# Fourier attention: a two-batch loop becomes a fully unrolled pipeline with five batches in flight

## The chip, the cores and the metric

The program runs on one core of a Trainium2 chip. The metric is the device time of one execution in microseconds (us), and a comparison takes the median of several executions.

## What is computed

The reference is a small decoder over x of 16 batches, 100 tokens and 512 features: Fourier attention, attention over a context, a mixture of experts, a recurrence, a masked attention and a routed block, each one followed by a residual addition and a layer norm. Only the first of the six is touched. The input file shows its weights (W_q, W_kv and W_o, each 512 x 512). What the kernel computes from them, for each batch b of X[100, 512]:

```
q = X Wq',  kv = X Wkv'                  W' = W with the Fourier matrix folded in, per head of 32
q, kv scaled to unit length in each head
c = running sum of kv over the tokens    (a product with a triangle of ones)
v = q * c as complex numbers             (per head: 16 + 16 numbers)
X = layer_norm(X + v Wo')                Wo' = W_o with the inverse Fourier matrix folded in
```

## The kernel before, in words

`build` (L2391) runs six stages one after the other. Between two stages it clears the semaphores of the stage and meets at a barrier of all engines (L2417, L2418), so nothing of a later stage overlaps with an earlier one. X (tokens on partitions) and XT (features on partitions) stay in SBUF between the stages. All arithmetic is in float32, and the profile records one matmul with 512 columns as two PE instructions.

The Fourier stage is `stage_fft_attention` (L80). SP first loads three weights of 1 MB each, the Fourier matrices, the triangle and the identity (L116 to L121). PE waits for all seven of these transfers (L131). It then folds the Fourier matrix into the weights with 32 matmuls of 128 columns (L138) and 4 of 512 (L144), through two PSUM banks that ACT alone copies out (L188, L193).

After the folding comes a hardware loop (`Fori`) of 8 trips. A trip handles two batches, called par 0 and par 1, and every engine walks through the same list of phases, in each for par 0 and then for par 1:

- PE turns x (4 transposes, L154); ACT copies the result out to xbT (L200)
- PE projects: 4 matmuls of 512 columns with wq_f and 4 with wkv_f (L160); ACT squares both (L203); DVE sums the squares per head (L225); ACT forms the inverse root (L54, L58); DVE scales kn and qn (L229, L231)
- PE makes the running sum, one matmul with tri (L164); DVE multiplies the complex numbers (L239 to L245) into val
- PE turns val (L168); ACT copies it out (L209); PE multiplies by wo_f, 4 matmuls (L173)
- DVE adds x and takes the statistics (L248 to L251); POOL takes the inverse root of the variance (L271, L272); DVE scales (L254) into y
- PE turns y (L178); ACT copies it to XT (L213); POOL copies y to X (L275)

Each batch of a trip owns four PSUM banks, `bank(par, n)`. SP fetches the next two batches of x into xb only when the X and XT of the two batches before are saved (L125 to L127); that order is made by the semaphores s_xsaved and s_xTsaved. The stage that follows, the context attention, is unrolled, with its own pipeline written out by hand, and begins with loads of three weights of 1 MB (L331) for which its PE waits.

Of the kernel before, what the change touches and what calls it, by code (L numbers as in the profile page):

```python
# [6 lines left out]
ALU = mybir.AluOpType  # L7
ACT = mybir.ActivationFunctionType
AX = mybir.AxisListType
# [4 lines left out]
B = 16  # L14
T = 100
D = 512
P = 128
C = D // P
# [61 lines left out]
def stage_fft_attention(g):  # L80


    nc, PS, X, XT = g.nc, g.PS, g.X, g.XT
    with ExitStack() as st:
# [5 lines left out]
        xb = sb("xb", [T, 2, D])  # L90
        xbT = sb("xbT", [P, 2, C, T])
# [3 lines left out]
        straight, cross = sb("straight", [T, 2, D]), sb("cross", [T, 2, D])  # L95
        val = sb("val", [T, 2, D])
        valT = sb("valT", [P, 2, C, T])
        y = sb("y", [T, 2, D])
        stats = sb("stats", [T, 2, 8])
        s_w, s_fold, s_foldc = sem("weights_in"), sem("folded"), sem("fold_copied")  # L100
        s_xb = [sem("x_in_even"), sem("x_in_odd")]
        s_xT, s_xTc = sem("xT_psum"), sem("xT_copied")
        s_qk, s_sq, s_ss, s_rn, s_kn = sem("qk_psum"), sem("squares"), sem("head_sums"), sem("head_norms"), sem("kn_ready")
        s_cum, s_val, s_vT, s_vTc, s_o = sem("cumsum_psum"), sem("val_ready"), sem("valT_psum"), sem("valT_copied"), sem("o_psum")
        s_var, s_rstd, s_new, s_nT, s_xsaved, s_xTsaved = (sem("var_ready"), sem("rstd_ready"), sem("x_new"), sem("newT_psum"),
                                                          sem("x_saved"), sem("xT_saved"))
        s_dve = sem("dve_chain")
        s_pool = sem("pool_chain")
        block = st.enter_context(nc.Block())

        def bank(par, n):
            return PS[:, 4 * par + n, :]

        @block.sync
        def _(eng):
            for dst, src in ((wq_in, "L0_attn_W_q"), (wkv_in, "L0_attn_W_kv"), (wo_in, "L0_attn_W_o")):  # L116
                eng.dma_start(dst[:, :, :], g.d[src].rearrange("p (c n) -> p c n", c=C)).then_inc(s_w, 16)
            eng.dma_start(dft[:, :], g.d["dft"]).then_inc(s_w, 16)
            eng.dma_start(idft[:, :], g.d["idft"]).then_inc(s_w, 16)
            eng.dma_start(tri[:, :], g.d["tri"]).then_inc(s_w, 16)  # L120
            eng.dma_start(g.ident[:, :], g.d["ident"]).then_inc(s_w, 16)  # L121
            with eng.Fori(0, PAIRS) as it:
                for par in range(2):

                    eng.wait_ge(s_xsaved, it * 2 + par + 1)  # L125
                    eng.wait_ge(s_xTsaved, it * 2 + par + 1)
                    eng.dma_start(xb[:, par, :], g.d["x"][bass.ds(it * 2 * T + par * T, T), :]).then_inc(s_xb[par], 16)  # L127

        @block.tensor
        def _(eng):  # L130
            eng.wait_ge(s_w, 16 * 7)  # L131
            n = 0
            for w_in in (wq_in, wkv_in):
                for m in range(C):
                    if n >= 2:
                        eng.wait_ge(s_foldc, n - 1)
                    for c in range(C):
                        mm = eng.matmul(PS[:, n % 2, c * P:(c + 1) * P], w_in[:, m, c * P:(c + 1) * P], dft[:, :],  # L138
                                        start=True, stop=True)
                    mm.then_inc(s_fold, 1)  # L140
                    n += 1
            for m in range(C):
                eng.wait_ge(s_foldc, n - 1)
                eng.matmul(PS[:, n % 2, :], idft[:, :], wo_in[:, m, :], start=True, stop=True).then_inc(s_fold, 1)  # L144
                n += 1
            eng.wait_ge(s_foldc, n)
            with eng.Fori(0, PAIRS) as it:
                def nth(par):
                    return it * 2 + par + 1
                for par in range(2):  # L150
                    eng.wait_ge(s_xb[par], 16 * (it + 1))
                    eng.wait_ge(s_xTsaved, nth(par))
                    for c in range(C):
                        mm = eng.transpose(bank(par, 3)[:, c * T:(c + 1) * T], xb[:, par, c * P:(c + 1) * P], g.ident[0:T, 0:T])  # L154
                    mm.then_inc(s_xT, 1)
                for par in range(2):
                    eng.wait_ge(s_xTc, nth(par))
                    for n, w in ((0, wq_f), (1, wkv_f)):
                        for c in range(C):
                            mm = eng.matmul(bank(par, n)[0:T, :], xbT[:, par, c, :], w[:, c, :], start=c == 0, stop=c == C - 1)  # L160
                    mm.then_inc(s_qk, 1)
                for par in range(2):
                    eng.wait_ge(s_kn, nth(par))
                    eng.matmul(bank(par, 2)[0:T, :], tri[:, :], kn[:, par, :], start=True, stop=True).then_inc(s_cum, 1)  # L164
                for par in range(2):
                    eng.wait_ge(s_val, nth(par))
                    for c in range(C):
                        mm = eng.transpose(bank(par, 0)[:, c * T:(c + 1) * T], val[:, par, c * P:(c + 1) * P], g.ident[0:T, 0:T])  # L168
                    mm.then_inc(s_vT, 1)
                for par in range(2):  # L170
                    eng.wait_ge(s_vTc, nth(par))
                    for c in range(C):
                        mm = eng.matmul(bank(par, 1)[0:T, :], valT[:, par, c, :], wo_f[:, c, :], start=c == 0, stop=c == C - 1)  # L173
                    mm.then_inc(s_o, 1)
                for par in range(2):
                    eng.wait_ge(s_new, nth(par))
                    for c in range(C):
                        mm = eng.transpose(bank(par, 2)[:, c * T:(c + 1) * T], y[:, par, c * P:(c + 1) * P], g.ident[0:T, 0:T])  # L178
                    mm.then_inc(s_nT, 1)

        @block.scalar
        def _(eng):
            eng.preload_act_table_set("natural_log_exp_and_others")
            n = 0
            for w_f in (wq_f, wkv_f):
                for m in range(C):
                    eng.wait_ge(s_fold, n + 1)
                    eng.activation(w_f[:, :, m * P:(m + 1) * P], PS[:, n % 2, :].rearrange("p (c n) -> p c n", c=C),  # L188
                                   ACT.Copy).then_inc(s_foldc, 1)
                    n += 1  # L190
            for m in range(C):
                eng.wait_ge(s_fold, n + 1)
                eng.activation(wo_f[:, m, :], PS[:, n % 2, :], ACT.Copy).then_inc(s_foldc, 1)  # L193
                n += 1
            with eng.Fori(0, PAIRS) as it:
                def nth(par):
                    return it * 2 + par + 1
                for par in range(2):
                    eng.wait_ge(s_xT, nth(par))
                    eng.activation(xbT[:, par, :, :].rearrange("p c t -> p (c t)"), bank(par, 3)[:, 0:C * T], ACT.Copy).then_inc(s_xTc, 1)  # L200
                for par in range(2):
                    eng.wait_ge(s_qk, nth(par))
                    eng.activation(sq[:, par, :, :], PS[0:T, 4 * par:4 * par + 2, :], ACT.Square).then_inc(s_sq, 1)  # L203
                for par in range(2):
                    eng.wait_ge(s_ss, nth(par))
                    inv_sqrt(eng, ss[:, par, :, :], ss[:, par, :, :]).then_inc(s_rn, 1)
                for par in range(2):
                    eng.wait_ge(s_vT, nth(par))
                    eng.activation(valT[:, par, :, :].rearrange("p c t -> p (c t)"), bank(par, 0)[:, 0:C * T], ACT.Copy).then_inc(s_vTc, 1)  # L209
                for par in range(2):  # L210
                    b = it * 2 + par
                    eng.wait_ge(s_nT, nth(par))
                    eng.activation(XT[:, :, bass.ds(b * T, T)], bank(par, 2)[:, 0:C * T].rearrange("p (c t) -> p c t", c=C),  # L213
                                   ACT.Copy).then_inc(s_xTsaved, 1)

        @block.vector
        def _(eng):
            ch = Chain(eng, s_dve)
            with eng.Fori(0, PAIRS) as it:
                def nth(par):  # L220
                    return it * 2 + par + 1
                ch.loop(it, 14)
                for par in range(2):
                    eng.wait_ge(s_sq, nth(par))
                    eng.tensor_reduce(ss[:, par, :, :], sq[:, par, :, :].rearrange("p a (h j) -> p a h j", j=32), AX.X, ALU.add).then_inc(s_ss, 1)  # L225
# [32 lines left out]
        def _(eng):  # L258
# [5 lines left out]
            with eng.Fori(0, PAIRS) as it:  # L264
                def nth(par):
                    return it * 2 + par + 1
# [2256 lines left out]
```

## Time and profile before

| what | us |
|---|---|
| median of 3 runs (3582.85 to 3592.49) | 3590.12 |
| the profiled execution | 3594.24 |
| its span, first to last instruction | 3592.1 |
| Fourier stage, first instruction to the last save of XT | 375.9 |
| of it: before the first transpose of x | 26.8 |

The span is what the trace sees; the profiled execution's own time has 2.1 us around it. Columns of a row of the timeline are the start, the duration, engine, line, operation and tiles, the count of merged instructions, and in brackets how long the engine was idle before and who ended that. A matmul's recorded duration includes the time of its results to arrive, so the distance between starts, not the duration, is what one matmul costs in a dense row.

### The profile page before, as it was taken

How to read it: one execution, taken by the hardware profiler on the slowest of the kernel's cores; microseconds unless marked ns; L12 is line 12 of the kernel's file. 1: busy time of each engine (PE TensorE's matmuls, PEld its weight loads, DVE VectorE, ACT ScalarE, POOL GpSimd, SP SyncE). 2: the span in 40 equal slices, each digit the busy share in tenths (PEclk: the TensorE clock that was granted, in tenths of full speed). 3: DMA queues.
4: the chain of work that ended last, by engine and by line, in shares of the span. 5: the costliest groups of instructions: out<-in, count | busy, mean ns of one | idle time of the engine just before them, and what ended most of it. 6: DMA issues, size and time to landing. Idle time of an engine off the chain costs nothing. (4 is left out here: it accounts for less than half of the span.)

```text
span 3592.1 us, 58637 instructions
## 1 busy us (share of the span) xinstructions
PE 3127.7 (87%) x25074; PEld 1907.1 (53%) x25074; DVE 1157.3 (32%) x2403; ACT 850.3 (24%) x1655; POOL 473.4 (13%) x717
## 2 busy tenths in 40 slices
PE   6777689999998999999968999999599999938685
PEld 3223345555554467776645676666355555517461
DVE  2333112222223111101124655556314444463314
ACT  2111234444442011111112232222122222201210
POOL 0000000000001501111122222233100000000001
PEclk9777799999999999999987888788699999967696
DMA  1000102111001655555531000000200000030211
GB/s 47 9 9 9 67 24 71 48 48 41 18 15 38 186 170 188 188 188 180 177 85 72 2 2 2 2 2 2 75 17 26 18 26 26 10 154 7 88 47 37
DMA packets 56189, 217.62 MB, mean 61 GB/s; under 512 B 8396, under 2 KB 9717, under 8 KB 43141
## 3 DMA queue, kind: packets, MB, share of 16 engines
q1 hardware_dynamic: 44132, 190.75, 14.7%
q0 software_dynamic: 11808, 23.26, 3.5%
q8 instruction: 193, 3.16, 0.4%
q14 instruction: 56, 0.45, 0.0%
HBM read 170.14 MB, written 43.84 MB: 60 GB/s over the span
## 5 line engine op out<-in xcount | busy, mean ns | idle before, releaser
L818 PE MATMUL PS<-moe_rowsT,moe_wg 128*128 128x256 f32 x800 | 182.6, 381 | 28.1 <-issue 28.1
L1022 DVE TENSOR_TENSOR moe_hid<-PS,moe_sg 128x512 f32<-128x512 f32 x50 | 34.6, 691 | 498.0 <-ACT moe_sg L871 498.0
L505 ACT ACTIVATE ca_E<-PS 128x800 f32<-128x800 f32 (+1 forms) x192 | 159.7, 832 | 131.9 <-PE PS L409 129.9
L396 PE MATMUL PS<-ca_wv,ca_ctx 128*128 128x512 f32 (+1 forms) x384 | 188.5, 615 | 0.1
L818 PEld LDWEIGHTS PS<-moe_rowsT,moe_wg 128*128 128x128 f32 x800 | 150.0, 190 | 62.6 <-issue 44.4
L818 PE MATMUL PS<-moe_rowsT,moe_w 128*128 128x256 f32 x800 | 180.8, 379 | 0.0
L1790 PE MATMUL PS<-ma_wv,ma_ctx 128*128 128x512 f32 (+1 forms) x384 | 176.9, 604 | 0.8 <-DVE ma_V L1900 0.8
L830 PE MATMUL PS<-moe_w,moe_hid 128*128 128x512 f32 x400 | 175.8, 592 | 1.5 <-issue 1.5
L377 PE MATMUL PS<-ca_ctx,ca_wk 128*128 128x361 f32 x512 | 172.0, 479 | 2.4 <-DVE ca_QT L533 2.4
L1780 PE MATMUL PS<-ma_ctx,ma_wk 128*128 128x361 f32 x512 | 164.0, 473 | 0.7 <-ACT ma_QT L1857 0.7
L818 PEld LDWEIGHTS PS<-moe_rowsT,moe_w 128*128 128x128 f32 x800 | 152.0, 190 | 20.7
L1870 ACT ACTIVATE ma_E<-PS,ma_shift,ma_scale 128x800 f32<-128x800 f32 (+1 forms) x96 | 97.9, 1019 | 267.4 <-PE PS L1812 265.5
L1084 POOL DMA_INDIRECT homes<-moe_back,moe_goes_ids x50 | 77.5, 1549 | 539.8 <-ACT moe_back L887 539.8
L377 PEld LDWEIGHTS PS<-ca_ctx,ca_wk 128*128 128x128 f32 x512 | 92.2, 189 | 62.3 <-issue 17.7
L1780 PEld LDWEIGHTS PS<-ma_ctx,ma_wk 128*128 128x128 f32 x512 | 94.5, 189 | 56.6 <-issue 2.2
L409 PE MATMUL PS<-ca_qpair,ca_KT 32*128 32x200 f32 (+1 forms) x1536 | 118.4, 378 | 4.9 <-ACT ca_E L505 4.9
L830 PEld LDWEIGHTS PS<-moe_w,moe_hid 128*128 128x128 f32 x400 | 75.9, 190 | 86.8 <-issue 85.5
L871 ACT ACTIVATE moe_sg<-PS 128x512 f32<-128x512 f32 x50 | 29.9, 598 | 335.2 <-PE PS L818 335.2
L1790 PEld LDWEIGHTS PS<-ma_wv,ma_ctx 128*128 128x128 f32 (+1 forms) x384 | 66.7, 183 | 79.0 <-issue 75.6
L423 PEld LDWEIGHTS PS<-ca_E,ca_V 128*32 128x32 f32 (+1 forms) x3072 | 65.0, 110 | 78.2 <-issue 59.2
L1509 DVE SCALAR_TENSOR_TENSOR rec_xf<-PS,rec_cols,rec_xx 128x200 f32<-128x200 f32 x160 | 64.1, 422 | 125.4 <-PE PS L1206 125.2
L545 DVE COPY ca_KT<-PS 128x361 f32<-128x361 f32 x64 | 34.2, 534 | 210.8 <-PE PS L377 210.8
(432 smaller groups left out, 5286.2 us busy)
## 6 DMA issues: line engine op xcount, KB each, us to landing
moe_w<-in_moe_W SPq DMA_DIRECT2D x52, 1024.0 KB, 7.1
moe_wg<-in_moe_Wg SPq DMA_DIRECT2D x26, 1024.0 KB, 4.9
slots<-ca_zero SPq DMA_DIRECT2D x10, 1320.0 KB
moe_rows<-slots SPq DMA_DIRECT2D x25, 528.0 KB, 7.9
ca_ctx<-in_ctxT SPq DMA_DIRECT2D x16, 722.0 KB, 5.2
ma_ctx<-in_ctxT SPq DMA_DIRECT2D x16, 722.0 KB, 4.2
rb_w_a<-in_L_ffn_wq SPq DMA_DIRECT2D x1, 4096.0 KB, 15.1
rb_w_c<-in_L_ffn_wo SPq DMA_DIRECT2D x1, 4096.0 KB
```

The lines of the kernel that those rows point to most:

```text
L377: mm = eng.matmul(PS[:, proj_bank(b, o), 0:S2], wk[:, c, o * P:(o + 1) * P], ctx[:, b % 2, c, :], start=c == 0, stop=c == C - 1)
L396: mm = eng.matmul(PS[0:n, proj_bank(b, 8 + m), :], ctx[:, b % 2, c, at:at + n], wv[:, c, :], start=c == 0, stop=c == C - 1)
L409: mm = eng.matmul(PS[0:n, 4 + r, 0:2 * T], KT[32 * r:32 * r + 32, b % 2, o, at:at + n], qpair[32 * r:32 * r + 32, b % 2, o, :, :].rearrang ...
L423: mm = eng.matmul(PS[32 * j:32 * j + 32, 2, at:at + T], V[0:n, b % 2, m, 8 * o + 4 * part + j, :], E[0:n, o % 2, m, 2 * part + j // 2, T * ...
L505: eng.activation(E[0:n, o % 2, u % 3, :, :], PS[0:n, 4:8, 0:2 * T], ACT.Exp, scale=HEAD_X ** -0.5).then_inc(s_e, 1)
L818: mm = eng.matmul(PS[:, k, o * ROWS:(o + 1) * ROWS], w[:, par, c, h * P:(h + 1) * P], rowsT[:, i % 2, c, :], start=c == 0, stop=c == C - 1)
L830: mm = eng.matmul(PS[:, 4 + h, :], hid[:, i % 2, c, h * P:(h + 1) * P], w2[:, par, c, :], start=c == 0, stop=c == C - 1)
L1084: eng.indirect_dma_start(g.homes[:, :], bass.IndirectOffsetOnAxis(goes_ids[:, i % 2, h:h + 1], 0), back[:, i % 2, h, :], None, compute_op= ...
L1509: eng.scalar_tensor_tensor(xfs[name][:, c, :], PS[:, bank(r), 0:SPAN], cols[:, 1 + f, c:c + 1], xx[:, c, :], ALU.add, ALU.mult).then_inc(s ...
L1780: mm = eng.matmul(PS[:, o % 2, 0:S2], wk[:, c, o * P:(o + 1) * P], ctx[:, b % 2, c, :], start=c == 0, stop=c == C - 1)
L1790: mm = eng.matmul(PS[0:n, (0, 1, 1)[m], :], ctx[:, b % 2, c, at:at + n], wv[:, c, :], start=c == 0, stop=c == C - 1)
L1870: eng.activation(E[0:n, G % 2, m, :, :], PS[0:n, 4:8, 0:2 * T], ACT.Exp, scale=scale[0:n, 3 * b + m:3 * b + m + 1], bias=shift[0:n, 3 * b ...
```

## The change

The loop is written out batch by batch (semaphores now count to constants), and each engine has its own order of steps. In step s PE turns the values of batch s-2, turns x of batch s+1, projects batch s, makes the running sum of batch s-1, does the output product of batch s-2 and turns the new rows of batch s-3. ACT and DVE have lists of the same kind. PSUM banks 0 to 3 hold two pairs of projections, bank 4 (CUM), 5 (OUT) and 6 (VT) have one tile each, and bank 7 (TURN) is shared by the turned x and the turned new rows. The 16 batches of x are loaded straight into X, each with a semaphore of its own and without a wait; xb, y and POOL's copy are gone. The folding uses eight banks, ACT and DVE each copy half of them out, and each weight is waited for by itself. The running sum's chain of semaphores on DVE becomes drains. The core of the diff, new lines only after the loads:

```
-            with eng.Fori(0, PAIRS) as it:
-                for par in range(2):
-                    eng.wait_ge(s_xsaved, it * 2 + par + 1)
-                    eng.wait_ge(s_xTsaved, it * 2 + par + 1)
-                    eng.dma_start(xb[:, par, :], g.d["x"][bass.ds(it * 2 * T + par * T, T), :]).then_inc(s_xb[par], 16)
+            eng.dma_start(g.ident[:, :], g.d["ident"]).then_inc(s_id, 16)
+            eng.dma_start(dft[:, :], g.d["dft"]).then_inc(s_wq, 16)
+            eng.dma_start(wq_in[:, :, :], g.d["L0_attn_W_q"].rearrange("p (c n) -> p c n", c=C)).then_inc(s_wq, 16)
+            eng.dma_start(X[:, 0, :], g.d["x"][0:T, :]).then_inc(s_x[0], 16)
+            eng.dma_start(wkv_in[:, :, :], g.d["L0_attn_W_kv"].rearrange("p (c n) -> p c n", c=C)).then_inc(s_wkv, 16)
+            eng.dma_start(X[:, 1, :], g.d["x"][T:2 * T, :]).then_inc(s_x[1], 16)
+            eng.dma_start(idft[:, :], g.d["idft"]).then_inc(s_wo, 16)
+            eng.dma_start(wo_in[:, :, :], g.d["L0_attn_W_o"].rearrange("p (c n) -> p c n", c=C)).then_inc(s_wo, 16)
+            eng.dma_start(tri[:, :], g.d["tri"]).then_inc(s_tri, 16)
+            for b in range(2, B):
+                eng.dma_start(X[:, b, :], g.d["x"][b * T:(b + 1) * T, :]).then_inc(s_x[b], 16)
...
+            def turn_x(b):
+                eng.wait_ge(s_x[b], 16)
+                if b == 0:
+                    eng.wait_ge(s_id, 16)
+                    eng.wait_ge(s_fold_act, C)
+                    eng.wait_ge(s_fold_dve, C)
+                else:
+                    eng.wait_ge(s_xTc, b)
+                    if b >= 5:
+                        eng.wait_ge(s_xTsaved, b - 4)
...
+            def project(b):
+                par = b % 2
+                eng.wait_ge(s_xTc, b + 1)
+                if b == 0:
+                    eng.wait_ge(s_fold_act, FOLDS // 2)
+                    eng.wait_ge(s_fold_dve, FOLDS // 2)
+                if b >= 2:
+                    eng.wait_ge(s_qn, b - 1)
+                for n, w in ((1, wkv_f), (0, wq_f)):
                     for c in range(C):
+                        mm = eng.matmul(PS[0:T, 2 * par + n, :], xbT[:, par, c * T:(c + 1) * T], w[:, c, :], start=c == 0, stop=c == C - 1)
+                mm.then_inc(s_qk, 1)
+
+            def run_sums(b):
+                if b == 0:
+                    eng.wait_ge(s_tri, 16)
+                else:
+                    eng.wait_ge(s_val, b)
+                eng.wait_ge(s_kn, b + 1)
+                eng.matmul(PS[0:T, CUM, :], tri[:, :], kn[:, b % 2, :], start=True, stop=True).then_inc(s_cum, 1)
...
+            def turn_new(b):
+                eng.wait_ge(s_new, b + 1)
+                eng.wait_ge(s_xTc, min(b + 5, B))
+                if b > 0:
+                    eng.wait_ge(s_xTsaved, b)
...
+            turn_x(0)
+            for s in range(B + 3):
+                if 0 <= s - 2 < B:
+                    turn_val(s - 2)
+                if s + 1 < B:
+                    turn_x(s + 1)
+                if s < B:
+                    project(s)
+                if 0 <= s - 1 < B:
+                    run_sums(s - 1)
+                if 0 <= s - 2 < B:
+                    output(s - 2)
+                if s >= 3:
+                    turn_new(s - 3)
...
+            take_x(0)
+            for s in range(B + 3):
+                if 0 <= s - 2 < B:
+                    take_val(s - 2)
+                if s + 1 < B:
+                    take_x(s + 1)
+                if s < B:
+                    square(s)
+                if s >= 3:
+                    take_new(s - 3)
+                if s < B:
+                    norms(s)
...
+            for s in range(B + 2):
+                if 0 <= s - 1 < B:
+                    values(s - 1)
+                if s < B:
+                    sums(s)
+                if s >= 2:
+                    add(s - 2)
+                if s < B:
+                    normalise(s)
+                if s >= 2:
+                    renew(s - 2)
...
+            for b in range(B):
+                inv_std(eng, g, stats[:, b % 2, 7:8], s_var, b).then_inc(s_rstd, 1)
```

The functions of ACT and DVE hold the same instructions as the phases before: take_x, square, norms, take_val and take_new are L200, L203, L54 and L58, L209 and L213; sums, normalise, values, add and renew are L225, L229 and L231, L239 to L245, L248 to L251 and L254. Each waits for its input, and for the reader of the buffer that it overwrites.

## Rows read from the trace of the kernel before

**Rows 1.** The page: TensorE's granted clock in 40 slices of 90 us
```profile
PEclk9777799999999999999987888788699999967696
```

**Rows 2.** Windows: stretch, length, busy of PE, PEld, DVE, ACT, POOL, clock, DMA
```profile
0.00:26.80 26.80, 14.00 (x72) 11.31 (x73) 0.00 (x0) 8.45 (x13) 0.40 (x6) 1.00 0.37 142
26.80:375.90 349.10, 258.09 (x608) 105.25 (x608) 109.59 (x208) 46.92 (x96) 23.00 (x48) 0.78 0.03 8
375.90:387.30 11.40, 0.00 (x0) 0.00 (x0) 2.63 (x2) 1.28 (x1) 0.54 (x1) 0.50 0.83 321
```

**Rows 3.** Waits of PE, 26.8 to 376 us: us in total, times, longest
```profile
PE PS L164 <- DVE fa_kn L229: 23.7, 8, 3.0
PE PS L178 <- DVE fa_y L254: 22.7, 16, 2.2
PE PS L168 <- DVE fa_val L245: 22.1, 16, 1.6
PE PS L154 <- DMA fa_xb<-in_x: 21.0, 14, 2.3
```

**Rows 4.** Timeline of PE in the second trip of the loop
```profile
67.44 0.92 PE L154 MATMUL PS<-ident,fa_xb 100*128 100x100 f32 x4 [2.30 <-DMA fa_xb<-in_x]
...
69.72 4.95 PE L160 MATMUL PS<-fa_wq_f,fa_xbT 128*100 128x512 f32 x8
...
77.95 3.60 PE L160 MATMUL PS<-fa_wq_f,fa_xbT 128*100 128x512 f32 x8
...
81.38 3.60 PE L160 MATMUL PS<-fa_wkv_f,fa_xbT 128*100 128x512 f32 x8
...
87.94 2.89 PE L164 MATMUL PS<-fa_kn,fa_tri 100*100 100x512 f32 x4 [2.97 <-DVE fa_kn L229]
...
95.14 9.32 PE L173 MATMUL PS<-fa_wo_f,fa_valT 128*100 128x512 f32 x16
```

**Rows 5.** Windows: the second trip as a whole (columns of rows 2)
```profile
67.44:111.70 44.26, 32.83 (x78) 13.59 (x79) 13.71 (x26) 5.88 (x12) 2.87 (x6) 0.77 0.03 9
```

**Rows 6.** Timeline of PE in the context stage, at the full clock
```profile
871.14 1.98 PE L396 MATMUL PS<-ca_wv,ca_ctx 128*128 128x512 f32 x4
873.06 0.72 PE L423 MATMUL PS<-ca_E,ca_V 128*32 128x100 f32 x24
...
876.81 0.56 PE L441 MATMUL PS<-ident,ca_y 100*128 100x100 f32 x4
877.30 0.62 PE L409 MATMUL PS<-ca_qpair,ca_KT 32*128 32x200 f32 x8
```

**Rows 7.** Timeline of the first two trips: lags between engines
```profile
63.06 0.56 PE L178 MATMUL PS<-ident,fa_y 100*128 100x100 f32 x4 [2.20 <-DVE fa_y L254]
...
63.76 0.50 ACT L213 ACTIVATE XT<-PS 128x400 f32 x1 [10.71 <-PE PS L178]
...
89.71 0.69 DVE L239 TENSOR_TENSOR fa_straight<-fa_qn,PS 100x512 f32<-100x512 f32 x1
...
91.89 0.20 DVE L245 COPY fa_val<-fa_straight 100x32 f32<-100x32 f32 x1
```

**Rows 8.** Timeline of the folding
```profile
11.81 6.69 PE L138 MATMUL PS<-fa_dft,fa_wq_in 128*128 128x128 f32 x32 [11.81 <-DMA ident<-in_ident]
...
22.03 3.79 PE L144 MATMUL PS<-fa_wo_in,fa_idft 128*128 128x512 f32 x8
```

**Rows 9.** DMA issues of 370 to 400 us: count, KB, us to landing
```profile
ca_wq<-in_L_xattn_Wq SPq DMA_DIRECT2D x1, 1024.0 KB, 4.9
...
ca_wv<-in_L_xattn_WV SPq DMA_DIRECT2D x1, 1024.0 KB, 9.0
```

**Rows 10.** Timeline of the end of the stage
```profile
370.63 0.69 DVE L248 TENSOR_TENSOR fa_y<-fa_xb,PS 100x512 f32<-100x512 f32 x1 [1.76 <-PE PS L173]
...
375.37 0.51 ACT L213 ACTIVATE XT<-PS 128x400 f32 x1 [1.01 <-PE PS L178]
```

**Rows 11.** Windows: the context stage in its steady part (columns of rows 2)
```profile
600.00:1000.00 400.00, 400.00 (x3817) 206.39 (x3816) 98.11 (x212) 183.65 (x293) 32.15 (x33) 1.00 0.13 40
```

More of the change, by code:

```diff
@@ L142, in _ @@
[L142 to L179, printed above, removed]
@@ new lines, in _ @@
+            for n in range(8):
+                m = n % C
+                w_in, s_in = ((wq_in, s_wq), (wkv_in, s_wkv))[n // C]
+                if m == 0:
+                    eng.wait_ge(s_in, 32 if n == 0 else 16)
+                for c in range(C):
+                    mm = eng.matmul(PS[:, n, c * P:(c + 1) * P], w_in[:, m, c * P:(c + 1) * P], dft[:, :], start=True, stop=True)
+                mm.then_inc(s_fold, 1)
+            eng.wait_ge(s_wo, 32)
+            for m in range(C):
+                eng.wait_ge(s_fold_dve if m % 2 else s_fold_act, m // 2 + 1)
+                eng.matmul(PS[:, m, :], idft[:, :], wo_in[:, m, :], start=True, stop=True).then_inc(s_fold, 1)
@@ new lines, in turn_x @@
+            def turn_x(b):
[8 more added lines that the diff above has]
+                        eng.wait_ge(s_xTsaved, b - 4)
+                for c in range(C):
+                    mm = eng.transpose(PS[:, TURN, c * T:(c + 1) * T], X[:, b, c * P:(c + 1) * P], g.ident[0:T, 0:T])
+                mm.then_inc(s_xT, 1)
@@ new lines, in run_sums, with turn_val @@
+            def run_sums(b):
[5 more added lines that the diff above has]
+                eng.matmul(PS[0:T, CUM, :], tri[:, :], kn[:, b % 2, :], start=True, stop=True).then_inc(s_cum, 1)
+            def turn_val(b):
+                eng.wait_ge(s_val, b + 1)
+                if b > 0:
+                    eng.wait_ge(s_vTc, b)
+                for c in range(C):
+                    mm = eng.transpose(PS[:, VT, c * T:(c + 1) * T], val[:, b % 2, c * P:(c + 1) * P], g.ident[0:T, 0:T])
+                mm.then_inc(s_vT, 1)
@@ new lines, in output @@
+            def output(b):
+                eng.wait_ge(s_vTc, b + 1)
+                if b > 0:
+                    eng.wait_ge(s_y, b)
+                for c in range(C):
+                    mm = eng.matmul(PS[0:T, OUT, :], valT[:, b % 2, c * T:(c + 1) * T], wo_f[:, c, :], start=c == 0, stop=c == C - 1)
+                mm.then_inc(s_o, 1)
+            def turn_new(b):
+                eng.wait_ge(s_new, b + 1)
+                eng.wait_ge(s_xTc, min(b + 5, B))
+                if b > 0:
+                    eng.wait_ge(s_xTsaved, b)
+                for c in range(C):
+                    mm = eng.transpose(PS[:, TURN, c * T:(c + 1) * T], X[:, b, c * P:(c + 1) * P], g.ident[0:T, 0:T])
+                mm.then_inc(s_nT, 1)
@@ L195, in _ @@
[L195 to L214, printed above, removed]
@@ new lines, in _, with take_x @@
+            for n in range(0, 8, 2):
+                w_f, m = (wq_f, wkv_f)[n // C], n % C
+                eng.wait_ge(s_fold, n + 1)
+                eng.activation(w_f[:, :, m * P:(m + 1) * P], PS[:, n, :].rearrange("p (c n) -> p c n", c=C), ACT.Copy).then_inc(s_fold_act, 1)
+            for m in range(0, C, 2):
+                eng.wait_ge(s_fold, 8 + m + 1)
+                eng.activation(wo_f[:, m, :], PS[:, m, :], ACT.Copy).then_inc(s_fold_act, 1)
+            def take_x(b):
+                eng.wait_ge(s_xT, b + 1)
+                if b >= 2:
+                    eng.wait_ge(s_qk, b - 1)
+                eng.activation(xbT[:, b % 2, :], PS[:, TURN, 0:C * T], ACT.Copy).then_inc(s_xTc, 1)
@@ new lines, in square, with norms, take_val @@
+            def square(b):
+                eng.wait_ge(s_qk, b + 1)
+                if b >= 2:
+                    eng.wait_ge(s_ss, b - 1)
+                eng.activation(sq[:, b % 2, :, :], PS[0:T, 2 * (b % 2):2 * (b % 2) + 2, :], ACT.Square).then_inc(s_sq, 1)
+            def norms(b):
+                eng.wait_ge(s_ss, b + 1)
+                inv_sqrt(eng, ss[:, b % 2, :, :], ss[:, b % 2, :, :]).then_inc(s_rn, 1)
+            def take_val(b):
+                eng.wait_ge(s_vT, b + 1)
+                if b >= 2:
+                    eng.wait_ge(s_o, b - 1)
+                eng.activation(valT[:, b % 2, :], PS[:, VT, 0:C * T], ACT.Copy).then_inc(s_vTc, 1)
@@ new lines, in take_new @@
+            def take_new(b):
+                eng.wait_ge(s_nT, b + 1)
+                eng.activation(XT[:, :, b * T:(b + 1) * T], PS[:, TURN, 0:C * T].rearrange("p (c t) -> p c t", c=C), ACT.Copy).then_inc(s_xTsaved, 1)
+            take_x(0)
[10 more added lines that the diff above has]
+                    norms(s)
@@ new lines, in _, with sums @@
+            for n in range(1, 8, 2):
+                w_f, m = (wq_f, wkv_f)[n // C], n % C
+                eng.wait_ge(s_fold, n + 1)
+                eng.tensor_copy(w_f[:, :, m * P:(m + 1) * P], PS[:, n, :].rearrange("p (c n) -> p c n", c=C)).then_inc(s_fold_dve, 1)
+            for m in range(1, C, 2):
+                eng.wait_ge(s_fold, 8 + m + 1)
+                eng.tensor_copy(wo_f[:, m, :], PS[:, m, :]).then_inc(s_fold_dve, 1)
+            def sums(b):
+                eng.wait_ge(s_sq, b + 1)
+                if b >= 2:
+                    eng.wait_ge(s_qn, b - 1)
+                eng.tensor_reduce(ss[:, b % 2, :, :], sq[:, b % 2, :, :].rearrange("p a (h j) -> p a h j", j=32), AX.X, ALU.add).then_inc(s_ss, 1)
@@ new lines, in normalise @@
+            def normalise(b):
+                par = b % 2
+                eng.wait_ge(s_rn, b + 1)
+                if b >= 2:
+                    eng.wait_ge(s_cum, b - 1)
+                rn = ss[:, par, :, :].unsqueeze(3)
+                eng.tensor_tensor(heads(kn[:, par, :]), heads(PS[0:T, 2 * par + 1, :]), rn[:, 1].broadcast_to([T, 16, 32]), ALU.mult).then_inc(s_kn, 1)
+                eng.tensor_tensor(heads(qn[:, par, :]), heads(PS[0:T, 2 * par, :]), rn[:, 0].broadcast_to([T, 16, 32]), ALU.mult).then_inc(s_qn, 1)
@@ new lines, in values @@
+            def values(b):
+                par = b % 2
+                q4, k4, s4, x4, v4 = (a.rearrange("p (h s k) -> p h s k", s=2, k=16) for a in
+                                      (qn[:, par, :], PS[0:T, CUM, :], straight[:, :], cross[:, :], val[:, par, :]))
+                eng.wait_ge(s_cum, b + 1)
+                eng.wait_ge(s_qn, b + 1)
+                if b >= 2:
+                    eng.wait_ge(s_vT, b - 1)
+                eng.drain()
+                eng.tensor_tensor(straight[:, :], qn[:, par, :], PS[0:T, CUM, :], ALU.mult)
+                eng.tensor_tensor(x4[:, :, 0, :], q4[:, :, 0, :], k4[:, :, 1, :], ALU.mult)
+                eng.tensor_tensor(x4[:, :, 1, :], q4[:, :, 1, :], k4[:, :, 0, :], ALU.mult)
+                eng.drain()
+                eng.tensor_tensor(v4[:, :, 0, :], s4[:, :, 0, :], s4[:, :, 1, :], ALU.subtract)
+                eng.tensor_tensor(v4[:, :, 1, :], x4[:, :, 0, :], x4[:, :, 1, :], ALU.add)
+                eng.drain()
+                eng.tensor_copy(v4[:, :, :, 0:1], s4[:, :, :, 0:1]).then_inc(s_val, 1)
@@ L262, in _ @@
[L262 to L276 removed]
+            eng.memset(g.neg_half[:, :], -0.5)
```

116 lines of the change are left out of this document (25 added, 91 removed).

## The prediction, made before the changed kernel ran

> **What bounds the kernel now.** I read the page first: of the 40 slices of the clock, the second to fifth stand at 0.7 while most of the rest stand at 0.9 [rows 1]. That is the Fourier stage. Its windows show it ending at 375.9 us of 3592.1, with 349.1 us for the loop, PE busy for 258.1 of them at a clock of 0.78, DVE busy 109.6, ACT 46.9 and POOL 23.0 [rows 2]. So no other engine is near its limit; PE is the one with the most work, but it is idle for 91 us and runs slow besides. The waits say what it is idle for: the four phases in which a trip has nothing else to offer, kn, val, y and the fetch of x, sum to 89.5 us, 11.2 for each of the 8 trips [rows 3]. The timeline of one trip shows the rest: the projections go at a distance of 3.43 us for 8 records once warm (77.95 to 81.38), that is 0.429 us for a record and 0.86 for a matmul of 512 columns; the first records after a wait go at twice that, since the row at 69.72 takes 4.95 where 3.60 is normal, and the output row at 95.14 takes 9.32 where 16 records at the full clock need 7.0 [rows 4]. The stage is thus bound by the latency of a chain through four engines, and pays a second time in clock, 1.2 GHz instead of 2.4 after each idle piece.
>
> The size of both: a trip takes 44.26 us, PE busy 32.83 [rows 5]. Its work at the full clock is 26 matmuls of 0.86 (22.3) and 24 transposes, about 2.9 by the price below: 25.2. So 11.4 us are idle and some 7.6 slow clock, for two batches.
>
> **The change part by part.** *Steady state.* In a step PE has 13 matmuls of 512 columns: 13 x 0.859 = 11.17 us. It has 3 groups of 4 transposes. The nearest row, the same shape at the full clock in a dense stretch, starts at 876.81 and is followed at 877.30, so 0.49 a group, 1.47 for three [rows 6]. Going over from 512-column matmuls to something else costs more than the matmuls: 4 records from 871.14 should end at 872.86, and the next begins at 873.06, so 0.20 once a step, after the output product [rows 6]. Sum 12.84.
>
> What stalls it? Bank TURN. turn_x(s+1) needs take_new(s-4), the copy of the group that PE turned just before. From the start of such transposes to ACT's copy is 0.70 us, the copy takes 0.50, and some 0.06 brings it back to PE: 1.26 us [rows 7]. In that time PE has that group and turn_val, 0.98, so it waits 0.28. **The period is 13.1 us a batch**, against 22.1 now (44.26 / 2).
>
> The other engines must fit beneath it. Counting from the end of project(s): the running sum of batch s-1 is there at 1.1, and DVE needs 2.4 for the values (89.71 to 91.89 and 0.20 more [rows 7]), so val is ready at 3.5; PE asks for it at 5.0, after 0.86 of running sum, 3.44 of output, 0.20 and 0.49 of turn_new. Slack 1.5 us. Then DVE has the head sums to 4.6, the addition with its statistics to 6.2, kn and qn to 7.5 and the renewal to about 8; its busy time is 6.9 a batch and ACT's 2.9 [rows 5], and kn is not asked for before 13.1. On ACT the norms stand behind take_new, which PE releases at 5.2: they start at 5.7 rather than 4.6, but DVE isn't free for kn before 6.2, so this wait is covered. The added waits on DVE (s_qn, s_vT, s_cum of two batches back) are all met a step earlier. POOL loses its copy and keeps two short operations. SP's 14 loads of x without a wait, 2.8 MB, move beside PE's work and behind the weights; they cost nothing as long as the third batch is there at 28 us, and by the rate at which 3 MB land in 9.0 us or a little more [rows 9] they end near 20.
>
> *Start.* Now the folding starts at 11.81 when all seven transfers are in [rows 8]. wq is the third issue, at about 1.7 us, and the same size with an empty queue lands 4.9 us after its issue [rows 9]: fold from 6.6. Its 32 short records run in 6.7 us at the low clock [rows 8], shortened to about 6 without the two-bank wait; those of wkv 3.9 more at the full clock, those of wo 3.44 (3.79 in the row [rows 8]): 19.9. wkv and wo have landed by 9.6 and 12.3. Then turn_x(0), its copy, turn_x(1): the first projection at 21.7, where now the loop only begins at 26.8 [rows 2] with its transposes.
>
> *Fill and end.* project(0) ends at 28.5, project(1) at 36.05. Step 2 has a hole: after the running sum of batch 0 PE has nothing to do until its values are there, 2.6 us; project(2) ends at 47.3. A wait of that length is followed by the low clock in [rows 4]; I add 2.0 (the 4.95 - 3.60 of the projection row is 1.35, the 9.32 - 7.0 of the output row 2.3): 49.3. Step 3 has no turn_new before it and takes 12.35: 61.7. Twelve steps of 13.1 bring project(15) to 218.9. What is left then on PE is 2 running sums, 3 output products and 5 groups of transposes, 14.4 us; a wait for kn(15), which comes 7 us after the projection while PE is through at 5.3, so 1.7; and the last chain from addition to XT, 5.25 from its DVE row to ACT's end [rows 10], without the turns counted above: 21.3 in all. **The stage ends at 240.2 instead of 375.9: 135.7 us less.** The next stage begins with its own 11.4 us of loading [rows 2] as before, and nothing else moves. The profiled execution, 3594.24 for a span of 3592.1, becomes 3458.5; it stands 4.1 above the median shown, so I predict 3590.1 - 135.7 = 3454.4.
>
> Unknown prices. The change of phase on PE: 0 to 0.2 us at each of the six of a step, where I have one at 0.2 and the rest inside 0.49; that is -0.3 to +0.6 a step, -4 to +8 in all. The start: no gain (7 us worse) to 3 better. Clearing some twenty more semaphores between the stages is in no row; the whole boundary takes under 1 us from the last save to the next issue, so I bound it at -0 to +2 and take 0.
>
> **The rivals.** *The clock drops once a step.* In each step three groups of transposes and the small wait stand together, about 1.8 us without a large matmul. In the rows every resumption after an idle piece is slow, and at 67.44 the transposes themselves take 0.92 for what takes 0.56 at 63.06 [rows 4, 7]. If each cluster costs the 1.35 to 2.3 us of a resumption, 13 steps cost 18 to 30: 3472 to 3484, centre 3476. Against it: the context stage mixes such transposes in and holds 1.00 for 400 us with PE busy all the time [rows 11]. The Trainium skill, "TensorE: Matmul & The Clock Gate", Part 4: PE-mode transpose, says that transposes don't count as activity of PE in the way matmuls do, which speaks for this rival; by that rule the time would be its 3476, by the row of the context stage my 3454. Chance 0.13.
>
> *A phase comes late every step.* If DVE's values take over 1.5 us longer than in the trace, or the order on DVE or ACT makes val, valT or new late, each step waits. At a period of 16 us, 2.9 more, 13 steps make 38: 3492. For it: each of the four waits of rows 3 is 1.3 to 3.0 us long. Against it: in the new order the shortest of these lags has 1.5 us of slack. Chance 0.08.
>
> *Slower than before: the full clock never comes.* If the many short waits and transposes keep PE at 1.2 GHz all through, a step is 13 x 1.71 + 3 x 0.7 and some = 25 us, more than the 22.1 of now; from the third step on that is 13 x 11.9 = 155 and for the fill 20 more than forecast: about 3630. It decides where the period passes 21.5 us, that is where under a quarter of the steady stretch has the full clock. Against it are the same rows: eight trips regain the clock in mid-projection. Chance 0.02.
>
> *It overlaps better:* no bank stall, no phase costs, no low clock in the fill: 12.6 a step, 3442 or a little below. Chance 0.05, outside the forecast's own. *The change doesn't do what it says,* some wait (TURN's, for example) making two batches alternate as now: then the stage keeps most of its 22 us a batch and only the start's 6 us are gained, 3584. Chance 0.01.
>
> **How the numbers follow.** The forecast has 0.71, with an own range of 3444 to 3466. The range 3442 to 3477 takes in half of the clock rival too and leaves out the rest, some 0.2. A measurement of this kernel can tell 0.3%, 11 us; every case but the slow one is well below that: faster 0.97, same 0.01, slower 0.02.
>
> **What the changed profile would show.** The stage's last save of XT near 240 us; the clock in slices two to three at 0.9 to 1.0; PE's idle time in the steady part only before turn_x, 0.2 to 0.4 us each; project rows 12.8 to 13.4 apart; DVE and ACT busy as before, a larger share; the first fold record near 6.6 us. I am wrong if waits of PE for val, kn or new appear in the steady part, if the transposes of a step take more than 0.5 a group, or if the first records of a projection are 0.85 apart in every step.

## The result, and the profile after

The changed kernel takes 3452.28 us in the median (4 runs, 3443.24 to 3457.86) against 3587.39 before (4 runs), a ratio of 0.9621 with a 95% interval of 0.9593 to 0.9648. On another chip (s11_after_again below) the pair came to 3450.53 against 3590.84, 0.9597 (0.9581 to 0.9614). The profiled execution has 3448.52 us around a span of 3446.7.

The page's clock, 40 slices of 86 us, answers to [rows 1]: the stretch at 0.7 is gone.

```profile
PEclk9988999999999999999968888878899999958596
```

The windows answer to [rows 2]. The columns are the same.

```profile
19.50:80.00 60.50, 56.52 (x165) 24.37 (x164) 25.57 (x48) 12.06 (x28) 1.49 (x4) 0.94 0.07 26
80.00:208.00 128.00, 124.92 (x383) 54.04 (x382) 66.27 (x133) 27.13 (x61) 7.52 (x21) 1.00 0.00 1
208.00:234.80 26.80, 20.63 (x65) 9.01 (x63) 14.58 (x30) 4.17 (x9) 2.87 (x8) 0.97 0.00 0
234.80:247.00 12.20, 0.03 (x1) 0.03 (x1) 2.63 (x2) 1.28 (x1) 0.54 (x1) 0.50 0.81 310
```

In the steady stretch PE is busy for 124.9 of 128 us at the full clock, while DVE is busy for half of it and ACT for a fifth. Before, PE was busy for three quarters of the loop at 0.78. The low clock is left in the fill (0.94) and the tail.

The waits of PE, 0 to 260 us, answer to [rows 3], which held 89.5 us:

```profile
PE PS L153 <- ACT XT L251: 3.8, 11, 0.3
PE PS L199 <- DVE X L319: 3.0, 1, 3.0
PE PS L182 <- DVE fa_val L306: 2.6, 1, 2.6
...
PE PS L175 <- DVE fa_kn L287: 2.0, 1, 2.0
PE PS L153 <- ACT fa_xbT L231: 0.7, 1, 0.7
PE PS L190 <- ACT fa_valT L247: 0.6, 1, 0.6
```

val is waited for once, in the fill; kn, valT and the new rows once each, at the end; x from DRAM never. Only one wait comes back in every step, 11 times: turn_x behind the copy out of the shared bank TURN. A step in the timeline, which answers to [rows 4, 7]:

```profile
125.10 1.02 PE L175 MATMUL PS<-fa_kn,fa_tri 100*100 100x512 f32 x2
...
125.97 3.60 PE L190 MATMUL PS<-fa_wo_f,fa_valT 128*100 128x512 f32 x8
126.23 0.69 DVE L299 TENSOR_TENSOR fa_straight<-fa_qn,PS 100x512 f32<-100x512 f32 x1 [5.86 <-PE PS L175]
...
128.49 0.20 DVE L306 COPY fa_val<-fa_straight 100x32 f32<-100x32 f32 x1
...
129.40 0.51 PE L199 MATMUL PS<-ident,X 100*128 100x100 f32 x4
...
129.74 0.51 PE L182 MATMUL PS<-ident,fa_val 100*128 100x100 f32 x4
129.94 0.50 ACT L251 ACTIVATE XT<-PS 128x400 f32<-128x400 f32 x1 [3.62 <-PE PS L199]
...
130.59 0.53 PE L153 MATMUL PS<-ident,X 100*128 100x100 f32 x4 [0.34 <-ACT XT L251]
...
130.96 3.60 PE L166 MATMUL PS<-fa_wkv_f,fa_xbT 128*100 128x512 f32 x8
...
138.69 3.60 PE L190 MATMUL PS<-fa_wo_f,fa_valT 128*100 128x512 f32 x8
```

The output product comes back after 12.72 us (125.97 to 138.69): that is the period. val is finished at 128.69 and PE reaches it at 129.74, 1.05 us later. turn_x starts at 130.59 though PE had nothing before it from 130.08 on (129.74 and 0.34 for the group, as from 129.40 to 129.74): 0.51 us lost, of which the row calls only 0.34 idle, since the busy time of the group before it runs on until its results arrive.

The start and the fill:

```profile
6.93 5.81 PE L135 MATMUL PS<-fa_dft,fa_wq_in 128*128 128x128 f32 x32 [6.93 <-DMA fa_wq_in<-in_L_attn_W_q]
...
21.16 3.60 PE L166 MATMUL PS<-fa_wkv_f,fa_xbT 128*100 128x512 f32 x8
...
35.24 1.02 PE L175 MATMUL PS<-fa_kn,fa_tri 100*100 100x512 f32 x2
...
38.87 0.93 PE L182 MATMUL PS<-ident,fa_val 100*128 100x100 f32 x4 [2.61 <-DVE fa_val L306]
39.59 0.87 PE L153 MATMUL PS<-ident,X 100*128 100x100 f32 x4
40.26 6.08 PE L166 MATMUL PS<-fa_wkv_f,fa_xbT 128*100 128x512 f32 x8
```

After the hole (a stretch in which PE has nothing to do) of 2.61 us both groups of transposes take 0.72 and 0.67 in place of 0.34, and the projection 5.9 to the next start in place of 3.43: 3.2 us of low clock behind a wait of 2.6. The end, which answers to [rows 10], with the first instructions of the next stage:

```profile
234.28 0.51 ACT L251 ACTIVATE XT<-PS 128x400 f32<-128x400 f32 x1 [3.44 <-PE PS L199]
236.10 0.35 SPq L393 DMA_DIRECT2D ca_wq<-in_L_xattn_Wq  x1
...
246.97 7.14 PE L415 MATMUL PS<-XT,ca_wq 128*128 x16 [12.73 <-DMA ca_parity<-in_parity]
```

The stage ends at 234.8 us, 141.1 earlier than before, and the boundary to the next first matmul takes 12.2 us instead of 11.4. The rest, which the change doesn't touch, measures 3199.7 us (247.0 to the end) where it had 3204.8; over the profiled executions of this study, whatever the first stage, the same stretch takes 3196 to 3206. So of the 145 us between the two spans 140 are the change's, and the other 5 are no more than this scatter.

### The profile page after: what moved, and what is told of

Read it like the earlier page. It is cut to its first block and busy times, and to the rows that moved or that the text cites. A ratio compares the mean times of both kernels' runs of the same rounds, so it can differ in the third digit from the quotient of the medians.

```text
span 3446.7 us, 58534 instructions
## 1 busy us (share of the span) xinstructions
PE 3062.7 (89%) x25074; PEld 1882.2 (55%) x25074; DVE 1157.1 (34%) x2409; ACT 843.7 (24%) x1649; POOL 463.2 (13%) x701
## 5 line engine op out<-in xcount | busy, mean ns | idle before, releaser
L880 PEld LDWEIGHTS PS<-moe_rowsT,moe_wg 128*128 128x128 f32 x800 | 150.0, 190 | 62.6 <-issue 44.4
```

The lines of the kernel that those rows point to most:

```text
L880: mm = eng.matmul(PS[:, k, o * ROWS:(o + 1) * ROWS], w[:, par, c, h * P:(h + 1) * P], rowsT[:, i % 2, c, :], start=c == 0, stop=c == C - 1)
```

## The experiments

The theory was that the loop was bound by the latency of its chain of phases and paid for that twice, in idle time and in low clock after it, and that the new order is bound by PE's own work. The rivals: the hardware loop as such; the start; transposes that don't hold the clock up; DVE's list.

**One part of the change at a time, upwards from the kernel before.** s1_start has only the new start (the code cuts of this section show the core of each edit):

```
-            eng.wait_ge(s_w, 16 * 7)
...
+            for n in range(8):
+                m = n % C
+                w_in, s_in = ((wq_in, s_wq), (wkv_in, s_wkv))[n // C]
+                if m == 0:
+                    eng.wait_ge(s_in, 32 if n == 0 else 16)
...
```

> The kernel before with only the start of the change: a wait for each weight, eight banks for the folding, copies shared by ACT and DVE. The loop stays. My theory (the start is worth its own few us and nothing of the loop): first transpose of x at 20 instead of 26.8 us, stage end 6 to 7 us earlier, total -7 us, 0.998 of before. The rival (the start also puts the clock or the DMA of the loop in another state): a change of more than 12 us or none.

Ratio 0.9979 (0.9966 to 0.9991), 3587.47 us against 3592.60. The first transposes of x start at 21.35 and the stage ends at 370.2, 5.7 us earlier. Its loop starts 5.5 earlier (20 was expected for the first transposes), and the trips have kept their 44.3 us.

s2_unroll writes the loop out, with every order and wait as before:

```
-            with eng.Fori(0, PAIRS) as it:
+            for it in range(PAIRS):
```

> The kernel before with the hardware loop written out, same order, same waits, same fetch of x. My theory (the trip is bound by the chain of phases, so the loop as such costs nothing): trips stay 44.3 us, within 0.5 us, total the same. The rival (branches and register waits cost something at every trip boundary and every wait): trips of 42 us or less, 15 us or more in all.

Ratio 1.0004 (0.9989 to 1.0019). The last saves of XT in the first and in the eighth trip start at 64.67 and at 375.40: a trip takes 44.4 us, against 44.3 with the hardware loop. The loop as such was worth nothing.

s3_unroll_x adds to that the loading of all x ahead, into a tile for 16 batches; the fetch no longer waits for the saves (DVE does, before it writes y again):

```
-                    eng.wait_ge(s_xsaved, it * 2 + par + 1)
-                    eng.wait_ge(s_xTsaved, it * 2 + par + 1)
...
```

> Unrolled as before, and all of x loaded ahead into a tile of its own, so that no trip waits for a fetch; still two batches in lockstep. My theory: the 2.6 us of waiting for x go from each trip, and of the clock little comes back since the other three waits of a trip stay: trips of 41 to 42 us, 18 to 26 us in all. The rival (the fetch was the wait that took the clock down): trips under 40 us, over 35 us in all.

Ratio 0.9927 (0.9904 to 0.9951), 3570.85 us. The stage ends at 351.6, 24.2 us earlier, and a trip takes 40.9 (the new rows of par 1 are turned at 64.08 in the first trip and at 350.17 in the last). The fetch was worth 3.4 us a trip. From here to the 234.8 of the change are 117 us; 6 of them are the start, the rest is the new order, the banks that it needs, and two small things that came with it and were not tried by themselves. Of these the drains on DVE shorten nothing: the values take 2.46 us (126.23 to 128.69), where they took 2.38 with the chain of semaphores [rows 7]. What the loss of POOL's copy is worth is not shown.

**How much of it was the clock?** s10_filled is the kernel before with PE kept busy while it waits: transposes of the identity, whose result nobody reads, ahead of each wait (one of the four places is shown):

```
...
+                    for _ in range((24, 0)[par]):
+                        eng.transpose(bank(0, 3)[:, 0:T], g.ident[0:T, 0:P], g.ident[0:T, 0:T])
                     eng.wait_ge(s_kn, nth(par))
...
```

> The kernel before, with transposes of the identity into bank 3 of batch 0 put ahead of PE's waits: 18 before the wait for x, 24 before kn, 10 before each val, 18 and 5 before y; 0.086 us each at the full clock, about 7.3 us a trip, each group shorter than its wait. Nothing else changes, no wait is gone. My theory (of the 19 us that a trip is above its 25.2 us of work, 7.6 are low clock, and only idle time takes the clock down): clock near 1.00 in the loop, trips of 37 to 38 us in place of 44.3, stage end near 320, total 50 us or more below before. The rival (transposes don't count as activity, or the idle time is what costs and the clock is a side matter): trips of 43 us or more, total within 12 us of before.

Ratio 0.9925 (0.9905 to 0.9945), a gain of 26 us from added work, but half of what I expected: trips of 40.9 us, between what the theory and the rival said. The clock was 0.96. It still fell once in a trip, between the last output product and the projections. Hence a second one with more filler:

> s10_filled with more filler transposes, so that PE's idle time in a trip is nearly all covered: 22 and 9 before the waits for x (the 9 into the other batch's bank 3), 32 before kn, 19 and 17 before val, 24 and 9 before y, 132 in all. In s10_filled a trip took 40.9 us and the clock still fell once, before the projections, whose first group took 5.17 to 5.29 in place of 3.60. Theory: it doesn't fall now, trips of 39.1 (1.8 less), so that the low clock on the path of a trip of before was 5.2 us and not the 7.6 of the prediction, the rest of the gap being idle time; clock 1.00, stage end near 337. The rival (filler itself delays the real work by now): trips stay at 40.9 or grow, at a clock of 1.00.

Ratio 0.9899 (0.9883 to 0.9916), 3551.67 us. Its windows, and a trip of its timeline:

```profile
100.00:300.00 200.00, 191.42 (x1081) 114.18 (x1080) 71.27 (x135) 29.88 (x61) 16.28 (x34) 1.00 0.03 10
```

```profile
143.30 2.08 PE L152 MATMUL PS<-ident 100*128 100x100 f32 x22
...
147.46 3.60 PE L162 MATMUL PS<-fa_wq_f,fa_xbT 128*100 128x512 f32 x8
...
161.20 2.91 PE L166 MATMUL PS<-ident 100*128 100x100 f32 x32
164.33 2.30 PE L168 MATMUL PS<-fa_kn,fa_tri 100*100 100x512 f32 x4 [0.22 <-DVE fa_kn L237]
...
171.21 7.03 PE L179 MATMUL PS<-fa_wo_f,fa_valT 128*100 128x512 f32 x16
...
182.43 2.08 PE L152 MATMUL PS<-ident 100*128 100x100 f32 x22
```

The clock is 1.00, the projection row is back at 3.60 and the output row at 7.03 (before 4.95 and 9.32 [rows 4]), and a trip takes 39.13 us (143.30 to 182.43). The chain is the same as before, so the low clock cost a trip of before 44.26 - 39.13 = 5.1 us, a quarter of the gap to its work; the rest was waiting. The filler itself delays nothing: from the end of the projections to the running sum there are 3.13 us with 32 filler transposes (161.20 to 164.33) and as many with the 24 of s10_filled.

**The waits inside the new order.** s4_turn_new_early moves one step:

```
+                if 3 <= s < B:
+                    turn_new(s - 3)
                 if 0 <= s - 2 < B:
                     output(s - 2)
-                if s >= 3:
+                if s >= B:
                     turn_new(s - 3)
```

> The changed kernel with turn_new placed ahead of the output product, so that the shared bank TURN is free long before turn_x asks for it. My theory: the wait of 0.34 us before turn_x goes from 11 steps, period 12.4 instead of 12.73, stage end 3.7 us earlier than the changed kernel's 234.8. The rival (the wait only moves, to turn_val or to the output product): period stays at 12.7.

Ratio 0.9582 (0.9553 to 0.9610). The two running sums of its timeline are 12.20 us apart, with 3.43 for each group of projections and no wait:

```profile
132.94 1.02 PE L175 MATMUL PS<-fa_kn,fa_tri 100*100 100x512 f32 x2
133.80 0.51 PE L199 MATMUL PS<-ident,X 100*128 100x100 f32 x4
134.14 3.60 PE L190 MATMUL PS<-fa_wo_f,fa_valT 128*100 128x512 f32 x8
137.58 0.51 PE L182 MATMUL PS<-ident,fa_val 100*128 100x100 f32 x4
137.93 0.51 PE L153 MATMUL PS<-ident,X 100*128 100x100 f32 x4
138.27 3.60 PE L166 MATMUL PS<-fa_wkv_f,fa_xbT 128*100 128x512 f32 x8
...
145.14 1.02 PE L175 MATMUL PS<-fa_kn,fa_tri 100*100 100x512 f32 x2
```

The wait was worth 0.53 a step (12.73 less 12.20), not the 0.34 that its row shows. The stage ends at 227.3, 7.5 us earlier: 5.8 are 11 steps of 0.53, and 1.7 come from the fill, where the low clock after the same hole cost the projection 0.8 us this time instead of 2.5. That part is chance.

```profile
40.22 4.42 PE L166 MATMUL PS<-fa_wkv_f,fa_xbT 128*100 128x512 f32 x8
```

s7_values_plus3 takes from the other side, and lengthens DVE's values:

```
+                for k in range(3):
+                    eng.tensor_tensor(spare[:, k, :], qn[:, par, :], PS[0:T, CUM, :], ALU.mult)
```

> The changed kernel, with three more multiplications of 0.60 us (the straight product again, into a spare tile) between the running sum and the values, 1.8 us more on DVE in each step. It has 1.05 us of slack there (val at 128.69, PE at turn_val from 129.74). My theory: turn_val waits 0.8 us in each step, but the TURN wait of 0.51 runs beside it and goes, so the period rises by 0.3 only, to 13.0, stage end near 239. The rival (DVE's own list becomes the chain, since sums, addition and kn all come later): 13.5 and more.

```profile
132.46 0.51 PE L200 MATMUL PS<-ident,X 100*128 100x100 f32 x4
133.59 0.56 PE L183 MATMUL PS<-ident,fa_val 100*128 100x100 f32 x4 [0.63 <-DVE fa_val L309]
133.99 0.51 PE L154 MATMUL PS<-ident,X 100*128 100x100 f32 x4
...
145.50 0.51 PE L200 MATMUL PS<-ident,X 100*128 100x100 f32 x4
```

This is a single run, as are the next two, so they are read by their timelines. The period is 13.04 us (132.46 to 145.50), 0.3 more for 1.8 us of work: turn_val waits 0.8 (133.59 less 132.46 and 0.34), and turn_x no more. The waits overlap as reckoned. The stage ends at 244.1 instead of the 239 expected, 9.3 us after the changed kernel's. The eleven steps make 3.9 of that. The rest had been left out: 1.1 in step 3 and 0.9 in step 15, which now wait for val too, and 3.5 in the tail, where PE waits for val once more and the longer wait for kn(15) is followed by the low clock. The fill's wait for val of 4.4 us in place of 2.6 is not among them: less low clock came after it (5.16 where the changed kernel has 6.08), and project(2) ends at 49.5 and 49.6.

```profile
228.02 1.52 PE L176 MATMUL PS<-fa_kn,fa_tri 100*100 100x512 f32 x2 [2.90 <-DVE fa_kn L288]
229.34 4.89 PE L191 MATMUL PS<-fa_wo_f,fa_valT 128*100 128x512 f32 x8
```

**Do transposes hold the clock up?** s5_turns_4x and s6_turns_12x repeat the transposes of the values:

```
-                for c in range(C):
+                for c in [*range(C)] * 12:
...
```

> The same with four times over: 3 groups more at 0.345 us, 1.04, less the 0.51 of waiting: period 13.3. The stretch of transposes is then 2.1 us long, near the 2.6 us of idle time in the fill after which the clock was low. By the clock rival: low clock at least in some steps and a mean of 14 or more. By my theory 13.3 and a clock of 1.00.

> The changed kernel, with the four transposes of the values made twelve times over in every step (same data, same place). 11 groups more at 0.345 us, less the 0.51 that PE waits for TURN in that time anyway: 3.3 us a step, 16.0 in place of 12.73. By the clock rival of the prediction (transposes don't hold the clock up, as the Trainium skill says in TensorE: Matmul & The Clock Gate, Part 4) the clock falls in each step, in a stretch of some 5 us of transposes alone: the matmuls after it are 0.85 us apart at first, the period is 18 us or more. By my theory (only idle time takes the clock down) it stays at 1.00 and at 16.0.

The periods are 13.22 and 15.97 us, at a clock of 1.00 from 80 to 208 us in both. From the timeline of s6_turns_12x, in the fill and in the steady part:

```profile
39.31 5.99 PE L182 MATMUL PS<-ident,fa_val 100*128 100x100 f32 x48 [2.61 <-DVE fa_val L306]
45.14 0.51 PE L153 MATMUL PS<-ident,X 100*128 100x100 f32 x4
45.48 3.60 PE L166 MATMUL PS<-fa_wkv_f,fa_xbT 128*100 128x512 f32 x8
```

```profile
152.49 4.28 PE L182 MATMUL PS<-ident,fa_val 100*128 100x100 f32 x48
156.61 0.51 PE L153 MATMUL PS<-ident,X 100*128 100x100 f32 x4
156.95 3.60 PE L166 MATMUL PS<-fa_wkv_f,fa_xbT 128*100 128x512 f32 x8
```

A stretch of 4.8 us of nothing but transposes (turn_new, 48 of the values, turn_x) leaves the matmuls behind it at the full clock, 3.60 a row. In the fill the same 48 begin at the low clock (5.99 in place of 4.28) and end at the full one: the projection after them takes 3.60, where it took 6.08 in the changed kernel. The rival falls.

**Both gaps closed.** s8_both_gaps has s4's order and lets PE project batch 2 ahead of the values of batch 0, so that the fill has no hole:

```
-                if 0 <= s - 2 < B:
+                if 3 <= s < B + 2:
                     turn_val(s - 2)
...
                 if s < B:
                     project(s)
+                if s == 2:
+                    turn_val(0)
```

(take_val(0) on ACT moves behind take_x(3) in the same way.)

> The kernel of s4_turn_new_early, and in step 2 alone PE projects batch 2 before it turns the values of batch 0, so that the hole of 2.61 us in the fill has work in it. My theory (the hole costs its length and then the low clock: 2.5 us in the projection after it, 0.7 in the transposes): stage end 5.8 us earlier than the 227.3 of s4_turn_new_early, 221.5. The rival (the clock falls anyway in the fill, or the hole moves behind the next running sum): under 3 us. Total against before 0.957.

Ratio 0.9587 (0.9572 to 0.9603). The hole is gone: the projection of batch 3 starts at 48.52, 4.4 us earlier than in s4 and 6.1 earlier than in the changed kernel. But the stage ends at 224.8, only 2.5 below s4, since the wait for kn(15) in the tail, 2.18 us in both, was followed by the low clock here and not there:

```profile
208.73 1.82 PE L175 MATMUL PS<-fa_kn,fa_tri 100*100 100x512 f32 x2 [2.18 <-DVE fa_kn L293]
210.35 4.59 PE L190 MATMUL PS<-fa_wo_f,fa_valT 128*100 128x512 f32 x8
```

So against the changed kernel the hole did cost what was said (6.1 us), but the expectation of 5.8 below s4 missed: in s4 the hole had cost only 4.4, and the low clock came back in the tail. The stage's end lands where the rival had it, under 3 us, though not by the rival's mechanism, since the fill kept the full clock. Side by side with the changed kernel on one chip:

> The changed kernel itself, beside s12 on one chip: 0.962 of before.

> The kernel of s8_both_gaps beside the changed kernel. Theory: 8 to 11 us below it, 0.959 of before, the intervals of the two apart or nearly so. The rival (the 10 us of the stage are lost again in the scatter of the later stages): no difference.

3450.53 us (3441.81 to 3452.41) and 3441.65 (3440.96 to 3443.01); 0.9597 (0.9581 to 0.9614) and 0.9581 (0.9565 to 0.9597). The medians are 8.9 us apart and the stage ends 235.6 and 225.5, 10.1 apart. The intervals of the ratios still overlap, so that the profile says more clearly than the times that this version is the better one.

## Why the prediction was right

It said 3454 us, and the median is 3452.3; the likeliest case came in, with its mechanism. Several of its terms were off, and partly cancel. That the total is within 2 us is in part luck: the stage and the boundary behind it gained 140.3 us where 135.7 were forecast, while the medians of this pair lie 135.1 apart, and those of the pair on the other chip 140.3.

- **The bound.** Chain before, PE after: shown by the windows, and by s2, s3 and s14, which keep the chain and stay at 39 to 44 us a trip, whatever else they change.
- **The split of a trip** was the step that failed. The prediction put 7.6 us on slow clock and 11.4 on idle time, by taking busy time less work. With the clock held up the trip loses 5.1, so 5.1 is clock and the other 14.7 (39.13 less 24.4 of work, twice the 12.20 of s4) are waiting. The likely reason, which no run separates: PE's busy time includes the arrival of results after each group, and transposes at half speed that lay beside a wait. The window of [rows 5] also ends inside the next trip, whose first transposes start at 111.39; the mean of seven trips is 44.30 (last saves at 65.28 and 375.37). The sum doesn't suffer, because the forecast removed both.
- **The period** was 12.73, not 13.1. The 0.20 for going over from 512-column matmuls isn't paid here: 8 records of the output product take 3.43 to the next start. It had been taken from a change to weights of 32 columns. A group of transposes costs 0.345, not 0.49, which was the distance to matmuls of another shape. Against that the wait for TURN is 0.51, not 0.28, mainly because the transposes beside it are shorter; the way there and back is 1.19 us (129.40 to 130.59), not 1.26. Of it the way back is 0.15; the 0.06 of the prediction stands in no row of [rows 7]. 11.15 + 1.03 + 0.51 = 12.7.
- **The slack** of val was 1.05 us, not 1.5 (same cause), and s7 shows it used up as it should be.
- **The start**: first fold record at 6.93, first projection at 21.16; said were 6.6 and 21.7. That the first 32 fold matmuls run at the low clock is not borne out by the clock's record: the windows show 1.00 there [rows 2]. They do take 5.65 us (6.93 to 12.58) where the next 32 take 3.57; why stays open.
- **The fill**: the hole of 2.6 us came as said, in step 2; the low clock behind it cost 3.2, not 2.0.
- **The stage's end**: 234.8 instead of 240.2. Eleven steps of 0.37 less are 4.1 of it, and step 15, which has no turn_x and no wait for it and which I had counted in full, is 1.25 shorter (11.85 us). The tail took 21.5 us, 21.3 were said.
- **The boundary** grew by 0.8 us, against the 0 taken and the 2 allowed; 0.5 of it lies between the last save and the next issue. More semaphores aren't the reason: s2_unroll, which has those of before, goes from its last save to the next issue in 1.36 us, and s1 and s14, with the hardware loop, in 0.89 and 0.85; before it was 0.84 and after it is 1.31. It comes with the unrolled code; why stays open.
- **The rivals.** After step 2 the clock is at 1.00 in every step, up to 220 us; no phase but turn_x is late; nothing is near 16 or 25 us a step. One premise of the clock rival was misread: not every resumption after an idle piece was slow before, since the transposes at 63.06 take 0.56 after 2.20 us of idle time [rows 7]. (The middle of its 3472 to 3484 is 3478, not 3476.) The Trainium skill says in "TensorE: Matmul & The Clock Gate", Part 4: PE-mode transpose, that transposes don't engage the full clock as matmuls do. The trace doesn't agree: in s6_turns_12x the mean clock is 1.00 with 44 useless transposes a step.

## What to carry to other kernels

When each engine walks through the same phases for the same one or two items, read the waits of the busiest engine: if they name phases in turn, a pipeline over items is what helped here, and its period is that engine's own work plus what shared buffers add (here 12.2 and 0.5 us). Work out for each shared bank the way there and back (here 1.19 us) against what the engine has to do meanwhile, and put the producer as early in the step as its inputs allow. And look at fill and tail: a single hole of 2.6 us cost 4.4 to 6.1 here, by the stretches that s8_both_gaps won back.

## What was not expected of the hardware

- **Transposes both hold and raise TensorE's clock** here. 132 useless ones in a trip brought the granted clock from 0.77 [rows 5] to 1.00 and the whole kernel down by 37 us. In the fill of s6_turns_12x a group of 48 begins at the low clock and ends at the full one.
- **The same wait doesn't always have the same price.** Behind the hole of 2.61 us the first four matmuls of the projection took 6.08 us in one profile, 5.19 in another of the same kernel (s11_after_again) and 4.42 in s4; behind the wait of 2.18 us for kn(15) the running sum took 1.82 in s8 and 1.07 in s4. A forecast can only give such a term a range.
- **A row's idle time can be too small**: 0.34 shown where 0.53 came back once the wait was gone.
